# Spreading an attention factor over the partitions: two DMA transfers through one DRAM line in place of transposes and shuffles

**Profile.** How to read it: one execution, slowest core, us unless ns; L and a number is a source line. 1 busy time by engine, 2 the same in 40 slices (tenths; PEclk the granted TensorE clock), 3 DMA queues, 4 the chain that set the end, 5 groups by cost and what they waited for, 6 DMA issues and landing times.

```text
span 167.1 us, 2884 instructions; the slowest of 8 cores (165.2 to 167.1 us)
## 1 busy us (share of the span) xinstructions
PE 161.0 (96%) x1081; PEld 145.8 (87%) x1081; DVE 142.1 (85%) x371; ACT 85.5 (51%) x149; POOL 22.2 (13%) x40
## 2 busy tenths in 40 slices
PE   6999999999999999999999999999999999999990
PEld 6998788899988988999889889998898899997770
DVE  1789999699999999999998999979999995339971
ACT  4388819787984514463944233637052455543200
POOL 2202354160040040003000220000003100010000
PEclk9999999999999999999999999999999999999999
DMA  7799500910000040000002000000030000000033
GB/s 134 229 304 305 202 24 10 268 38 6 0 0 4 0 126 0 0 4 2 0 15 115 0 0 0 4 0 0 0 126 6 0 0 4 0 0 0 0 129 126
DMA packets 3325, 9.10 MB, mean 54 GB/s; under 512 B 496, under 2 KB 752, under 8 KB 3312
## 3 DMA queue, kind: packets, MB, share of 16 engines
q1 hardware_dynamic: 3168, 8.91, 17.6%
q10 hardware_dynamic: 144, 0.00, 0.0%
HBM read 6.82 MB, written 2.10 MB: 53 GB/s over the span
## 4 chain that ended last, share of the span: by engine, by line
PE 86%; DVE 9%; issue 1%; ACT 1%; POOL 0%; POOLq 0%
PE bank L259 14%; PE bank L261 14%; PE bank L260 14%; PE bank L1115 12%; PE bank L1274 5%; PE bank L1283 4%; PE bank L1275 4%; PE bank L1241 4%; PE bank L1240 4%; PE bank L1144 2%; PE bank L1133 2%; PE bank L1142 2%; PE bank L1298 2%; DVE y_gram L841 1%; DVE lang_grav L845 1%
## 5 line engine op out<-in xcount | busy, mean ns | idle before, releaser
L259 PE MATMUL bank<-ht_hi,w_lo 128*128 128x256 f32 x120 | 33.9, 282 | 0.0
L260 PE MATMUL bank<-ht_lo,w_hi 128*128 128x256 f32 x120 | 33.3, 277 | 0.0
L261 PE MATMUL bank<-ht_hi,w_hi 128*128 128x256 f32 x120 | 33.3, 277 | 0.0
L259 PEld LDWEIGHTS bank<-ht_hi,w_lo 128*128 128x128 f32 x120 | 22.6, 188 | 0.1
L260 PEld LDWEIGHTS bank<-ht_lo,w_hi 128*128 128x128 f32 x120 | 22.6, 188 | 0.1
L261 PEld LDWEIGHTS bank<-ht_hi,w_hi 128*128 128x128 f32 x120 | 22.5, 188 | 0.0
L541 ACT ACTIVATE z_hi<-bank 128x512 fp32r<-128x512 f32 x16 | 9.4, 588 | 12.0 <-PE bank L261 12.0
L1240 PE MATMUL bank<-z_lo,z_hi 128*128 128x256 f32 x64 | 14.9, 278 | 0.0
L1241 PE MATMUL bank<-z_half,z_hi 128*128 128x256 f32 x64 | 14.9, 278 | 0.0
L254 DVE TENSOR_TENSOR z_lo<-bank,z_hi 128x512 fp32r<-128x512 f32 x16 | 10.9, 683 | 3.1 <-ACT z_hi L541 3.0
L259 PE MATMUL bank<-wvo_hi,ht_lo 128*128 128x512 f32 x32 | 13.5, 422 | 0.0
(11 more groups left out here) (201 smaller groups left out, 412.3 us busy)
## 6 DMA issues: line engine op xcount, KB each, us to landing
xs<-in_x SPq DMA_DIRECT2D x3, 512.0 KB, 6.2
y_gram<-in_w_fold SPq DMA_DIRECT2D x2, 512.0 KB, 7.6
y_gram<-in_w_lang_t SPq DMA_DIRECT2D x2, 512.0 KB, 5.8
out_x<-x SPq DMA_DIRECT2D x2, 512.0 KB, 2.7
out_x<-x SPq DMA_DIRECT2D x3, 256.0 KB, 2.6
xs<-in_x SPq DMA_DIRECT2D x2, 256.0 KB, 2.8
lang_grav<-in_w_fold SPq DMA_DIRECT2D x1, 512.0 KB, 10.0
x<-in_w_fold SPq DMA_DIRECT2D x1, 512.0 KB, 10.8
```

What stands on the lines that cost most here:

```text
L259: nc.tensor.matmul(dst, lhs_lo, rhs_hi, start=(begins and n == 0), stop=False)
L260: nc.tensor.matmul(dst, lhs_hi, rhs_lo, start=False, stop=False)
L261: last = nc.tensor.matmul(dst, lhs_hi, rhs_hi, start=False, stop=(ends and n == len(pairs) - 1))
```

**Starting point.**

- time of the runs, median: 168.83 us
- time of the profiled execution: 169.03 us
- its span, the slowest core: 167.1 us
- TensorE matmul busy: 161.0 us, 96%
- VectorE busy: 142.1 us, 85%
- ScalarE busy: 85.5 us, 51%
- chain that ended last, by engine: PE 86%, DVE 9%, issue 1%, ACT 1%
- turn 1: first message matmul on TensorE: at 46.32 us
- turn 2: first message matmul on TensorE: at 81.85 us

**Task.**

```python
h = relu(layernorm(x))
q = einsum('c,bcn->bn', wq, h);  k = einsum('c,bcn->bn', wk, h)
scores = q[:, None, :] + k[:, :, None]
scores = where(scores > 0, scores, 0.01 * scores)
att = softmax(scores, axis=-1)
agg = einsum('bcn,bmn->bcm', h, att)
x = x + relu(einsum('oc,bcm->bom', adj, agg) + bm[None, :, None])
h = relu(layernorm(x))
x = x + second_layer(h)      # z_l, z_g, two Gram matrices, K, out, W_O
```

**Change tried.** From turn 1 on r leaves the 128 x 4 tile by one transfer into a DRAM line, in elements of 4 bytes and sorted as the rows need it, and a second transfer brings that line back into all 128 partitions of `r_rows`. Both are issued on the queue of SyncE. The wide exponential, the transposes of r from turn 1 on, the copy on ScalarE and the shuffles of r go, and so does the wait of TensorE for them. In turn 1 `attention` moves behind the second `z_low` and the first two low parts of the fold. The core of the diff:

```diff
+        r_line = nc.dram_tensor("r_line", [DT, P], F32, kind="Internal").ap()
...
+                if has_a and t > 0:
+
+                    sp.wait_ge(r_made, a + 1)
+                    sp.dma_start(r_line.rearrange("n p -> p n"), att_r[:], allow_slow_non_contiguous=True).then_inc(r_line_stored, 16)
+                    sp.wait_ge(r_line_stored, 16 * a)
+                    sp.dma_start(r_rows[:], r_line.rearrange("n p -> (n p)").unsqueeze(0).to_broadcast([P, D])).then_inc(
+                        r_rows_loaded, 16)
...
-                    if a < 2:
-                        nc.scalar.activation(att_r[:], k_pos[:], ACT.Exp, scale=SLOPE - 1.0).then_inc(r_made, 1)
-                    else:
-                        nc.scalar.activation(wide_r[:, :].rearrange("p (g n) -> p g n", n=DT),
-                                             k_pos[:].unsqueeze(1).to_broadcast([P, P // DT, DT]), ACT.Exp,
-                                             scale=SLOPE - 1.0).then_inc(r_made, 1)
+                    nc.scalar.activation(att_r[:], k_pos[:], ACT.Exp, scale=SLOPE - 1.0).then_inc(r_made, 1)
...
-                def rows_copy():
-
-                    act.wait_ge(r_rows_ready, a_count)
-                    nc.scalar.activation(r_rows[:], bank[:, r_bank(a), :], ACT.Copy).then_inc(r_rows_copied, 1)
-
                 if has_b:
                     z_high(0, 1)
                     if t == 1:
-                        rows_copy()
                         fold_high_part((0, 3))
...
-                    elif a > 1:
-                        dve.wait_ge(r_rows_ready, a_count)
-                        shuffle_rows(r_rows, bank[:, r_bank(a), 0:P], r_rows_copied)
-                    if a > 0:
-                        dve.wait_ge(r_rows_copied, a)
+                        dst, rows = att[:, :, :], bank[:, r_bank(a), :]
+                    else:
+                        dve.wait_ge(r_rows_loaded, 16 * a)
+                        dst, rows = att[:, :, :], r_rows[:]
...
                     z_low(0, 1)
-                    if t == 1:
-                        attention()
-                    elif has_n:
+                    if t > 1 and has_n:
                         norm_stats(n)
                     z_low(0, 0)
                 if t == 1:
                     fold_low_part((0, 3))
+                    attention()
                     norm_stats(n)
...
                     z_product(0, 1, range(DT), True, True)
-                    if t == 1:
-                        spread_r()
                     z_product(0, 0, range(DT), True, True)
...
-                if has_a and t > 1:
-                    spread_r()
...
-                    if has_a:
-                        pe.wait_ge(r_rows_copied, a)
```

More of the change, by code:

```diff
@@ L96, in program @@
         r_rows = sb("r_rows", [P, D])
-        wide_r = sb("wide_r", [P, P])
         wide_cols = sb("wide_cols", [P, P])
@@ L197, in program @@
         r_rows_ready = sem("r_rows_ready")
-        r_rows_copied = sem("r_rows_copied")
+        r_line_stored = sem("r_line_stored")
+        r_rows_loaded = sem("r_rows_loaded")
         att_made = sems("att_made", 2)
@@ L367, in _ @@
             for t in range(TURNS):
-                has_k, has_b, _, has_n = which(t)
-                n, b, k = t + 1, t - 1, t - 2
+                has_k, has_b, has_a, has_n = which(t)
+                n, a, b, k = t + 1, t, t - 1, t - 2
                 if has_b and has_n:
@@ L926, in attention @@
                         dve.wait_ge(r_rows_ready, 1)
-                    elif a > 1:
-                        dve.wait_ge(r_rows_ready, a_count)
-                        shuffle_rows(r_rows, bank[:, r_bank(a), 0:P], r_rows_copied)
-                    if a > 0:
-                        dve.wait_ge(r_rows_copied, a)
+                        dst, rows = att[:, :, :], bank[:, r_bank(a), :]
+                    else:
+                        dve.wait_ge(r_rows_loaded, 16 * a)
+                        dst, rows = att[:, :, :], r_rows[:]
                     for d in range(DT):
-                        last = nc.vector.tensor_scalar(att[:, d, :], bank[:, r_bank(a), :] if a == 0 else r_rows[:],
-                                                       att_c[:, d:d + 1], att_a[:, d:d + 1],
+                        last = nc.vector.tensor_scalar(dst[:, d], rows, att_c[:, d:d + 1], att_a[:, d:d + 1],
                                                        ALU.mult, ALU.max)
@@ L1363, in spread_r @@
                 def spread_r():
[L1365 to L1371, removed]
+                    pe.wait_ge(r_made, 1)
+                    spread(bank[:, r_bank(a), :], att_r, r_rows_ready)
                 if t == 0:
```

**Outcome.** New time over old: 1.334, so slower.

| | before | after |
|---|---|---|
| time of the runs, median | 168.82 us | 226.75 us |
| lowest to highest, 6 runs each | 168.46 to 169.93 us | 223.86 to 227.89 us |
| ratio, with its 95% interval | | 1.334 (1.328 to 1.339) |

The kernel became slower by a third.

A forecast was written before the change was run, and what follows sets the result against it. TensorE sets the pace over most of the kernel, but full VectorE in turn 1 waits for r's rows: 168.83 + 3.2 (turn 1) + 0.2 - 0.4 (removed transposes) = 171.8 us, range 169.9 to 175.0.

The forecast's parts named there:

- The step that failed: Store of r to the DRAM line: lands in 3.5 to 4 us, estimated from a 4 KB load that landed in 2.9 us.
- The direction: Whole kernel: slower than before, with a chance of 0.90; 0.06 for within 0.5% and 0.04 for faster.
- the mechanism: VectorE in turn 1 has no slack, so r's arrival in all rows decides; statistics begin at 47.6 instead of 44.41 us.
- the prediction's fastest case: Turn 1: transfers land in 2.2 us each, rows at about 43.2, statistics 0.7 us late; about 169.1 us (within 0.5%: chance 0.06).
- 45.7 was forecast: Turn 1: att_r is done at 38.78 us, so r is in all rows at about 45.7 us.
- the sum: Whole kernel: 168.83 + 3.2 + 0.2 - 0.4 = 171.8 us.
- 6.9: Store and load of r in a row, with 0.3 us of waits: about 6.9 us for the pair.
- 3.2 was forecast: Turn 1, VectorE: attention waits for the rows and takes 1.91 us, so the statistics begin 3.2 us later.
- 0.2 was put for turns 2 and 3 together: The 0.2 us added in the forecast's total, beside delays in turns 2 and 3 that TensorE's slack mostly takes.
- The load: Transfer of the line into all 128 partitions: 2.8 us, from a 256 KB load that landed in that time.
- Turns 2 and 3: Turn 2: rows at 78.3 instead of 77.33 us, a 1 us delay that TensorE's slack mostly takes; turn 3 alike.
- The removed work: Removed transposes return about 0.4 us; gains from VectorE's shuffles removed in turns 2 and 3 are off the path.

**Why the prediction was wrong.**

**The main cause.** The store writes 512 elements of 4 bytes, one behind the other, into a DRAM line of 2 KB. On the core that was read its packets have passed within 2.4 us, but the store is reported as done only 9.0 to 19.6 us after its issue (16.9 us in the middle of 8 cores and 3 turns). The load that brings the line back into 128 partitions has to wait for that, and VectorE's attention for the load. The same 512 writes put 512 bytes apart landed in 3.1 us, and that kernel, which read a row of x in place of r, took 172.81 us instead of 226.75; with the store left out it took 169.38 us, 1.0007 of before. So it is the density of the small writes in one stretch of DRAM. Neither their number nor their size explains it alone: 512 of 4 bytes at 16 bytes' distance landed in 4.1 us, and half of them, just as dense, still needed 7.7 to 16.8 us. Why dense writes are reported so late is not shown.

**The step that failed.** The prediction put the store at 3.5 to 4 us, from a load of 4 KB in small packets that had landed in 2.9 us. That row holds reads from DRAM; it says nothing of small writes that meet in one place. On the chain of one core the three stores take 48.7 us where 10.5 to 12 were put, about 37 us too little, beside an error of 226.75 - 171.8 = 55 us. With 14.8 us for the store and 6.0 for the load VectorE stood idle for 16.10 us in turn 1 of that core, and for 54.2 us in three turns, while its span grew by 54.7 us.

**What was right.** The direction, and the mechanism: the arrival of r decides, on a VectorE that has no slack in turn 1. VectorE came to the attention at 43.35 us, near the 43.2 us at which the prediction's fastest case let it begin. With the writes spread apart and a row of x loaded, one core had its rows at 45.89 us, where 45.7 was forecast, and the kernel took 172.81 us in its one run against 171.8 forecast. So the sum comes out near when the store lands in about 3 us, but in part by luck. That core makes r 0.8 us later than the core that the forecast was read from, and its two transfers took 6.3 us from r instead of 6.9. Against before it lost 2.4 us in turn 1, where 3.2 was forecast, and 1.5 us behind r of turn 3, where 0.2 was put for turns 2 and 3 together.

**The load** was put at 2.8 us and took 6.0 us from the line just written. A row of x, in the same broadcast, took 3.2 us, and with the store in pieces of 16 bytes that exchange alone was worth 182.74 - 173.64 = 9.1 us. This is the second mis-sized term: on the chain of one core the three loads take 19.9 us where 8.4 was put, about 11 us too little.

**Turns 2 and 3** were to be late by 1 us, which TensorE's slack would take. With the store as it is VectorE waited 17.5 us in turn 2 and 20.6 us in turn 3 of one core, far more than the slack that turn 2 had before, between 77.33 us, where the attention began, and 81.85 us, where TensorE asked for it.

**The removed work** was put at a gain of 0.4 us. With the store left out, and all shuffles, the transposes from turn 1 on and the copy gone, the kernel was at 169.38 us against 169.26 of before: no gain in sum. Turn 1 of every core was 0.9 us longer, and on the core read VectorE waits 0.81 us for ScalarE ahead of the moved attention; what the removed work returned by itself was not separated.

**The clock** was not in the sum. While TensorE had no work its granted clock fell to 0.50, the 1.2 GHz level; the message products of one core took 6.3 us more in all (mean 509 and 480 ns instead of 404 and 391). The Trainium skill, "TensorE: Matmul & The Clock Gate", section "What's actually happening", describes these two levels as depending on how busy the engine has been; the trace agrees, with 0.50 in a stretch without a matmul and 1.00 again later. This is a consequence of the wait: with no store the clock stayed at 0.997 to 1.000. How much of the 6.3 us lies on the path was not separated.

**What stays open.** How large the place is in which small writes hold one another up was not tried: it is only bracketed, dense (4 bytes apart) slow and 16 bytes apart fast. Why the landing scatters is open too. Half of the elements, just as dense, landed in 15.5 us in the middle of the 8 cores in turn 1 and in 8.3 us in turn 3, where all 512 took 18.0. That the stores of several cores hold one another up would fit this, but no run had the stores of one core alone. Why the load of the line just written is longer, by the fresh write or by its place, is not separated either.

**What to carry to other kernels.**

The landing time of a transfer is to be taken from a row with the same direction, piece size and layout: a load of small pieces does not price a store of small pieces. A column that has to cross DRAM is best written in the longest pieces it already has (here 16 bytes for each partition), and not sorted element by element into a dense line. The sorting can be left to whoever reads; here the reading of the four attention tiles with a stride took 2.69 us instead of 1.92. Writing the elements apart lands fast too, but how long a load of such a spread line takes was not measured. And a round trip through DRAM needs slack for two landings: with the store in pieces of 16 bytes it took 3.0 us for the store and 6.3 us for the load, and that kernel was still 1.080 of before.

**What the runs showed of the hardware that was not expected.**

Small writes that lie close together in DRAM are reported as done far later than they are sent: 2.4 us of packets, then 12 us in which the DMA engines are idle and the store has not landed. The Trainium skill, "DMA: Bandwidth & Descriptors", section Specifications, says that below 512 bytes the DMA does a read-modify-write. No run shows one, and the small size alone is not what costs here: 512 pieces of 4 bytes landed in 3.1 us when they were 512 bytes apart, and in 16.9 us when dense.

The landing of one and the same dense store scatters by a factor of two: 9.0 to 18.8 us over the 8 cores in turn 1 with 512 elements, 7.7 to 16.8 us over all cores and turns with 256.

Reading the line just written into all 128 partitions took 6.0 to 6.3 us on the cores read (4.4 to 6.6 us as medians of each core in the two kernels that do it). The same load of a row of x took 3.1 to 3.6 us on every core with no store, with the elements 512 bytes apart and with pieces of 16 bytes.
